# Criss-cross attention: row averages taken straight from the 128-pixel value groups, three planes kept in SBUF, column averages alone in the last stage

## Chip, cores and metric

The kernel runs on the 8 cores of one Trainium2 chip, one image of the batch on each core, with no exchange between cores. The metric is the device time of the slowest core in microseconds (us).

## The reference

Per image there are C = 512 channels on 96 x 96 pixels. Each pixel attends to its row and to its column (the pixel itself only once), with one softmax over both:

```python
q = einsum('nchw,oc->nohw', x, wq) + bq      # 64 channels
k = einsum('nchw,oc->nohw', x, wk) + bk      # 64 channels
v = einsum('nchw,oc->nohw', x, wv) + bv      # 512 channels
e_row = einsum('ncyx,ncyi->niyx', q, k)
e_col = einsum('ncyx,ncix->niyx', q, k)      # diagonal set to -1e30
attn  = softmax(concatenate([e_row, e_col], axis=1), axis=1)
a_row, a_col = attn[:, :w], attn[:, w:]
out = einsum('niyx,ncyi->ncyx', a_row, v) + einsum('niyx,ncix->ncyx', a_col, v)
return gamma * out + x
```

## The kernel before, in words

Every large product is made of float16 halves (hi and lo) with three matmuls for each float32 product. A block is 4 image rows, 384 pixels; there are 24 blocks (NB). The 512 channels are 4 chunks of 128 (CH). A value group is 128 pixels by 512 channels, 12 matmuls of 512 columns into one PSUM bank (`values`, L967), of which there are 3 per block, 72 in all. ScalarE keeps its hi half (`value_hi`, L554), VectorE its lo half (`value_lo`, L717), SyncE stores both to DRAM (`store_v`, L363) in a pixel-major tensor `v_dram`.

- **Blocks (0 to 170 us).** Per block: x is loaded (L504), scaled and split into halves (L519, L703), q and k are projected (L957), one value group is made, row energies (L981) and row exponentials (L545) are computed and stored to `row_exp_dram`.
- **Column energies (170 to 245 us).** 24 steps. GpSimd gathers columns of q and k (L475), VectorE copies k (`column_k`, L820), TensorE writes the negative diagonal (L1035) and the energies of four columns (L1039), VectorE takes their maximum (L834), every second step also subtracts it (L838), and sums (L824) the other steps. The remaining 48 value groups, two per block, are dealt over all later steps by `late_steps`. The x pixels for them are loaded again, 256 pixels of a block at a time, and split (`split_late_hi` L526, `split_late_lo` L710). `late_splits` puts the split of block b where the first late group of block b-2 is made.
- **Joint softmax (245 to 262 us).** Transposed statistics and a chain of 11 small VectorE operations, with value groups beside it on TensorE.
- **Weights (262 to 347 us).** 24 steps for column weights, then 24 for row weights: GpSimd multiplies by a factor (L480, L485), TensorE transposes (L1059, L1071), ScalarE and VectorE keep the halves. The last 27 or so value groups and the first loads of value tiles run here.
- **Averages (347 to 593 us).** 192 tiles: for each of the 4 chunks a tile of 4 rows and a tile of 4 columns, 24 times each. SyncE loads each tile from `v_dram` (`load_v`, L384, 96 partitions x 4 lines x 512 bytes), TensorE does 12 matmuls of 96 columns (L1086), VectorE (L924, L931, L934) or ScalarE (L665) adds it into one of two planes of 128 channels x 9216 pixels, GpSimd adds x for chunks 1 to 3 (L495), ScalarE's queue stores the output (L643, L656).

Each engine runs its instructions in the order written; semaphores (`s_...`) link them. SyncE's DMA instructions also wait and issue in the order written, so a wait in front of one DMA holds back all behind it. Loads of x are issued from ScalarE's queue, all else from SyncE's but the output.

Of the kernel before, what the change touches and what calls it, by code (L numbers as in the profile page):

```python
# [5 lines left out]
F32 = mybir.dt.float32  # L17
# [7 lines left out]
P = 128  # L25
CORES = 8
N, C, H, W = 8, 512, 96, 96
CQ = C // 8
# [15 lines left out]
XA = 4  # L44
LG = GR - 1
LATE_AT = P
LATE = BL - LATE_AT
XS = 3
VS = 4
VALUE_GROUPS = NB * GR  # L50
LATE_GROUPS = NB * LG
STEPS_W = 3 * NB + 2
STAT_STEP, COLW_STEP, ROWW_STEP = NB, NB + 2, 2 * NB + 2
V_MORE = 2
VE = 22 + V_MORE
RQ = 4
# [3 lines left out]

STEPS = [(g, row, j) for g in range(CH) for row in ((True, False) if g == 0 else (False, True)) for j in range(NB)]


def late_steps():


    joined = [0] * 2 + [STAT_STEP] * 2 + [STAT_STEP + 1] * 3 + [COLW_STEP]
    spread = [s for s in range(STEPS_W) if s not in joined]
    n = LATE_GROUPS - len(joined)
    return sorted([spread[i * len(spread) // n] for i in range(n)] + joined)  # L70


LATE_STEPS = late_steps()


def late_groups(step):

    for n in range(LATE_GROUPS):
        if LATE_STEPS[n] == step:
            yield n, n // LG, GR - LG + n % LG  # L80


def late_splits(step):

    for b in range(XS - 1, NB):
        if LATE_STEPS[(b - XS + 1) * LG] == step:
            yield b


def keepers():  # L90

    count, out = {"act": 0, "dve": 0}, []
    for g, row, j in STEPS:
        on_act = g > 0 and not row and j % 2 == 0
        engine = "act" if on_act else "dve"
        count[engine] += 1
        out.append((engine, count[engine]))
    return out


KEEPERS = keepers()


def tile_slots(own, more):


    slot, use, before, latest = [], [], [], {}
    for t in range(len(STEPS)):
        slot.append(t if t < own else slot[t - more])
        before.append(latest.get(slot[t]))  # L110
        latest[slot[t]] = t
        use.append(slot.count(slot[t]))
    return slot, use, before


def criss_cross(nc, x, wqkT, bqk, wvT, bv, gamma, out):
    ctx = ExitStack()
    with ctx:
# [7 lines left out]
        v_dram = nc.dram_tensor("v_dram", (CH, PX, 2 * P), F16, kind="Internal").ap()  # L126

        x_rows = x.rearrange("(c p) (b l) w -> b p c (l w)", p=P, l=L)
        x_chunk = x.rearrange("(c p) (b l) w -> c b p (l w)", p=P, l=L)
        out_chunk = out.rearrange("(c p) (b l) w -> c b p (l w)", p=P, l=L)  # L130
        x_wide = x.rearrange("(c p) (b l) w -> c b p (l w)", p=P, l=L * RQ)
        out_wide = out.rearrange("(c p) (b l) w -> c b p (l w)", p=P, l=L * RQ)
        v_cols = v_dram.rearrange("g (y x) e -> g y x e", x=S)
        v_rows = v_dram.rearrange("g (y x) e -> g x y e", x=S)

# [3 lines left out]
        wqk_hi = sb("wqk_hi", [P, CH, P], F16)  # L139
        wqk_lo = sb("wqk_lo", [P, CH, P], F16)  # L140
# [38 lines left out]
        x_late = sb("x_late", [P, 2, CH * LATE], F32)  # L179
        xh = sb("xh", [P, 2, CH, BL], F16)  # L180
        xl = sb("xl", [P, 2, CH, BL], F16)
        qk_all = sb("qk_all", [P, PX], F32)
        k_low = sb("k_low", [CQ, BL], F32)
        v_st = sb("v_st", [P, VS, CH, 2, P], F16)
        row_st = sb("row_st", [S, 2, BL], F32)
        colw_hi = sb("colw_hi", [S, S, S], F16)
        colw_lo = sb("colw_lo", [S, S, S], F16)
        roww_hi = sb("roww_hi", [S, S, S], F16)
        roww_lo = sb("roww_lo", [S, S, S], F16)
        kept = sb("kept", [P, PX], F32)  # L190
        col_exp = kept[0:S, :]
        sums = [(kept, qk_all)[g % 2] for g in range(CH)]
        sums_by_col = [t[:, :].rearrange("p (y x) -> p x y", x=S) for t in sums]
        v_in = sb("v_in", [P, 4 * BL], F32)
        col_more = sb("col_more", [P, 2 * BL], F32)
        v_more = sb("v_more", [P, V_MORE, L * 2 * P], F16)

        def addr(tensor):
            return nc.lookup_mloc(tensor).addr


        KEPT, X_BYTES = addr(kept), CH * BL * 4
        x_ring = [nc.alloc_sbuf_tensor_at(f"x_block{i}", [P, CH * BL], F32, offset=KEPT + i * X_BYTES)
                  for i in range(XA)]
        wv_in = nc.alloc_sbuf_tensor_at("wv_in", [P, CH * C], F32, offset=KEPT + XA * X_BYTES)
        wqk_in = nc.alloc_sbuf_tensor_at("wqk_in", [P, CH * P], F32, offset=KEPT + XA * X_BYTES + CH * C * 4)

        xh_late, xl_late = ([nc.alloc_sbuf_tensor_at(f"{name}_late{i}", [P, CH, LATE], F16,
                                                     offset=addr(t) + i * CH * LATE * 2) for i in range(XS)]
                            for name, t in (("xh", xh), ("xl", xl)))  # L210
# [12 lines left out]
        v_at += [addr(row_st)]
        v_at += [addr(v_more) + i * V_TILE for i in range(V_MORE)]
        assert len(v_at) == VE
        v_at += [addr(t) + i * V_TILE for t in (wv_hi, wv_lo) for i in range(CH * C * 2 // V_TILE)]
        v_at += [addr(v_st) + i * V_TILE for i in range(VS)]
        VT = len(v_at)
        V_SLOT, V_USE, V_BEFORE = tile_slots(VT, VT - stay)
        v_tile = [nc.alloc_sbuf_tensor_at(f"v_tile{i}", [S, L, 2, P], F16, offset=a) for i, a in enumerate(v_at)]  # L230
        res_at = [addr(x_late) + i * R_TILE for i in range(2 * CH * LATE * 4 // R_TILE)]
        res_at += [addr(t) + i * R_TILE for t in (xh, xl) for i in range(2 * CH * BL * 2 // R_TILE)]
        RT = len(res_at)
        res = [nc.alloc_sbuf_tensor_at(f"res{i}", [P, BL], F32, offset=a) for i, a in enumerate(res_at)]


        bank = [ctx.enter_context(nc.psum_tensor(f"bank{i}", [P, 512], F32)) for i in range(8)]
        qk_ps = bank[0][:, 0:BL]
        v_ps = [bank[1][:, :], bank[2][:, :]]
# [12 lines left out]
        b_ps = [bank[5 + i][:, 0:BL] for i in range(3)]  # L252

# [9 lines left out]
        s_wsc = sem("weights_scaled")  # L263
# [10 lines left out]
        s_xlate = [sem(f"x_late_loaded{i}") for i in range(2)]  # L274
# [13 lines left out]
        s_vst = [sem(f"v_stored{i}") for i in range(VS)]  # L288
# [20 lines left out]
        s_g = sem("g_ready")  # L309
        s_cw = sem("col_weight_ready")  # L310
# [3 lines left out]
        s_rin = [sem(f"row_exp_loaded{i}") for i in range(NB)]  # L314
# [36 lines left out]
        def _(sp):  # L351
# [764 lines left out]
```

## Time and profile before

| what | value |
|---|---|
| three runs | 595.17, 595.36, 642.5 us; median 595.36 us |
| profiled execution, slowest core | span 593.0 us (8 cores: 580.6 to 593.0 us) |
| median less that span | 2.4 us |
| TensorE, VectorE, ScalarE, GpSimd busy | 80%, 62%, 44%, 23% of the span |
| bytes moved | 134.93 MB, 228 GB/s over the span |

The profiled execution has no separate total of its own: the span is from its first to its last instruction, and 2.4 us is what the median of the runs has beside it. In the rows below, PE is TensorE, DVE VectorE, ACT ScalarE, POOL GpSimd, SP SyncE; a q behind a name is its instruction queue. PEclk 1.00 is a granted TensorE clock of 2.4 GHz, 0.50 is 1.2 GHz.

### The profile page before, as it was taken

How to read it: one execution, taken by the hardware profiler on the slowest of the kernel's cores; microseconds unless marked ns; L12 is line 12 of the kernel's file. 1: busy time of each engine (PE TensorE's matmuls, PEld its weight loads, DVE VectorE, ACT ScalarE, POOL GpSimd, SP SyncE). 2: the span in 40 equal slices, each digit the busy share in tenths (PEclk: the TensorE clock that was granted, in tenths of full speed). 3: DMA queues.
4: the chain of work that ended last, by engine and by line, in shares of the span. 5: the costliest groups of instructions: out<-in, count | busy, mean ns of one | idle time of the engine just before them, and what ended most of it. 6: DMA issues, size and time to landing. Idle time of an engine off the chain costs nothing.

```text
span 593.0 us, 10763 instructions; the slowest of 8 cores (580.6 to 593.0 us)
## 1 busy us (share of the span) xinstructions
PE 476.9 (80%) x4119; PEld 315.3 (53%) x4119; DVE 368.0 (62%) x578; ACT 258.9 (44%) x564; POOL 138.4 (23%) x160
## 2 busy tenths in 40 slices
PE   0499999999999999989999786485766677556943
PEld 0245555555555555445555476475655577445843
DVE  2778888888757788667774666582643237223632
ACT  0468787787866465455654461003400331013300
POOL 1000000000022231089740000000165107440275
PEclk9989999999999999999999987675965558555865
DMA  5547767776645434659989998999999999999997
GB/s 142 159 137 181 224 186 225 185 229 183 191 118 140 128 88 127 160 142 298 238 240 278 264 264 244 287 249 295 282 317 307 303 266 257 324 314 274 252 335 268
DMA packets 141890, 134.93 MB, mean 228 GB/s; under 512 B 8720, under 2 KB 130576, under 8 KB 141840
## 3 DMA queue, kind: packets, MB, share of 16 engines
q1 hardware_dynamic: 105264, 83.91, 50.6%
q10 hardware_dynamic: 36576, 50.34, 29.7%
q8 instruction: 33, 0.54, 0.4%
q14 instruction: 17, 0.14, 0.1%
HBM read 92.93 MB, written 41.29 MB: 226 GB/s over the span
## 4 chain that ended last, share of the span: by engine, by line
PE 50%; DMA 24%; DVE 9%; issue 5%; POOL 5%; SPq 3%; ACT 2%; ACTq 1%; POOLq 0%; DVEq 0%
PE bank L967 26%; DMA v_tile<-v_dram 16%; PE bank L957 8%; PE bank L1086 6%; DMA v_dram<-v_st 5%; POOL qk_all L495 4%; PE bank L981 3%; PE bank L1039 3%; DVE kept L931 2%; SPq L384 2%; DMA wqk_in<-in_wqkT 2%; ACTq L656 1%; DVE kept L924 1%; PE bank L1059 1%; DVE qk_all L924 1%
## 5 line engine op out<-in xcount | busy, mean ns | idle before, releaser
L1086 PE MATMUL bank<-colw_hi,v_tile 96*128 96x96 f16 x768 | 86.5, 254 | 42.1 <-DMA v_tile<-v_dram 33.0
L1086 PE MATMUL bank<-roww_hi,v_tile 96*128 96x96 f16 x768 | 75.3, 235 | 38.2 <-DMA v_tile<-v_dram 27.8
L1086 PEld LDWEIGHTS bank<-colw_hi,v_tile 96*128 96x128 f16 x768 | 74.1, 127 | 51.1 <-issue 30.7
L1086 PEld LDWEIGHTS bank<-roww_hi,v_tile 96*128 96x128 f16 x768 | 64.9, 115 | 46.1 <-issue 17.5
L495 POOL TENSOR_TENSOR qk_all<-res,qk_all 128x384 f32<-128x384 f32 x48 | 46.6, 996 | 168.4 <-DVE qk_all L924 147.5
L1086 PE MATMUL bank<-colw_lo,v_tile 96*128 96x96 f16 x384 | 80.8, 256 | 0.0
L967 PE MATMUL bank<-wv_hi,xh_late 128*128 128x512 f16 x192 | 73.0, 380 | 5.9 <-DVE v_st L717 5.9
L967 PE MATMUL bank<-wv_hi,xl_late 128*128 128x512 f16 x192 | 72.7, 379 | 0.0
L967 PE MATMUL bank<-wv_lo,xh_late 128*128 128x512 f16 x192 | 72.7, 379 | 0.0
L1086 PE MATMUL bank<-roww_lo,v_tile 96*128 96x96 f16 x384 | 69.8, 237 | 0.0
L475 POOL COPY qk_col<-qk_all 128x384 f32<-128x384 f32 x24 | 20.6, 866 | 205.0 <-ACT k_low L536 165.7
L665 ACT ACTIVATE qk_all<-bank,gbv,u_col 128x384 f32<-128x384 f32 x24 | 23.8, 1000 | 101.8 <-issue 41.5
L717 DVE SCALAR_TENSOR_TENSOR v_st<-bank,v_st 128x512 f16<-128x512 f32 x72 | 49.1, 682 | 25.4 <-ACT v_st L554 24.9
L554 ACT ACTIVATE v_st<-bank 128x512 f16<-128x512 f32 x72 | 42.8, 595 | 49.3 <-PE bank L967 49.2
L924 DVE SCALAR_TENSOR_TENSOR qk_all<-bank,u_row,qk_all 128x384 f32<-128x384 f32 x48 | 28.3, 615 | 32.6 <-PE bank L1086 32.2
L1086 PEld LDWEIGHTS bank<-colw_lo,v_tile 96*128 96x128 f16 x384 | 48.1, 125 | 0.0
L519 ACT ACTIVATE xh<-x_block,sc_tab 128x1536 f16<-128x1536 f32 x24 | 37.8, 1574 | 21.5 <-DVE sc_tab L699 21.5
L934 DVE TENSOR_SCALAR qk_all<-bank,u_col,gbv 128x384 f32<-128x384 f32 x24 | 22.2, 926 | 39.9 <-PE bank L1086 39.7
L1086 PEld LDWEIGHTS bank<-roww_lo,v_tile 96*128 96x128 f16 x384 | 43.5, 113 | 0.0
L703 DVE SCALAR_TENSOR_TENSOR xl<-x_block,sc_tab,xh 128x1536 f16<-128x1536 f32 x24 | 43.1, 1798 | 0.6 <-ACT xh L519 0.6
L710 DVE SCALAR_TENSOR_TENSOR xl_late<-x_late,sc_tab,xh_late 128x1024 f16<-128x1024 f32 x24 | 32.7, 1361 | 16.4 <-ACT xh_late L526 16.3
L924 DVE SCALAR_TENSOR_TENSOR kept<-bank,u_row,kept 128x384 f32<-128x384 f32 x48 | 27.3, 612 | 23.2 <-PE bank L1086 18.2
(133 smaller groups left out, 917.6 us busy)
## 6 DMA issues: line engine op xcount, KB each, us to landing
v_tile<-v_dram SPq DMA_DIRECT2D x192, 192.0 KB, 9.3
x_block<-in_x ACTq DMA_DIRECT2D x24, 768.0 KB, 6.8
v_dram<-v_st SPq DMA_DIRECT2D x72, 256.0 KB, 4.0
res<-in_x SPq DMA_DIRECT2D x72, 192.0 KB, 11.0
x_late<-in_x ACTq DMA_DIRECT2D x24, 512.0 KB, 5.3
out<-qk_all ACTq DMA_DIRECT2D x48, 192.0 KB, 6.5
kept<-in_x SPq DMA_DIRECT2D x6, 768.0 KB, 7.9
out<-kept ACTq DMA_DIRECT2D x6, 768.0 KB, 11.5
```

Of the source, the lines that this page charges most:

```text
L495: pool.tensor_tensor(part, res[n % RT][:, :], part, ALU.add).then_inc(s_added, 1)
L519: act.activation(xh[:, b % 2, :, :].rearrange("p c n -> p (c n)"), x_ring[b % XA][:, :], ACT.Copy, scale=sc_tab[:, b, 0:1]).then_inc(s_xh, 1)
L554: act.activation(v_st[:, q % VS, :, 0, :], v_ps[q % 2].rearrange("p (g c) -> p g c", g=CH), ACT.Copy, scale=1.0 / P_SCALE).then_inc(s_vhi, 1)
L665: act.activation(sums_by_col[g][:, j * L:(j + 1) * L, :], b_ps[t % 3].rearrange("p (l n) -> p l n", l=L), ACT.Identity, scale=u_col[:, 0:1 ...
L703: dve.scalar_tensor_tensor(out=xl[:, b % 2, :, :].rearrange("p c n -> p (c n)"), in0=x_ring[b % XA][:, :], scalar=sc_tab[:, b, 0:1], in1=x ...
L710: dve.scalar_tensor_tensor(out=xl_late[b % XS][:, :, :], in0=x_late[:, b % 2, :].rearrange("p (c n) -> p c n", c=CH), scalar=sc_tab[:, b, ...
L717: dve.scalar_tensor_tensor(out=v_st[:, q % VS, :, 1, :], in0=v_ps[q % 2].rearrange("p (g c) -> p g c", g=CH), scalar=1.0 / P_SCALE, in1=v_ ...
L924: dve.scalar_tensor_tensor(out=sums[g][:, at], in0=b_ps[t % 3], scalar=u_row[:, j:j + 1], in1=sums[g][:, at], op0=ALU.mult, op1=ALU.add).t ...
L934: dve.tensor_scalar(columns, by_col, u_col[:, 0:1], gbv[:, g:g + 1], ALU.mult, ALU.add)\
L957: last = pe.matmul(qk_ps, w[:, c, :], v[:, b % 2, c, :], start=c == 0 and i == 0, stop=c == CH - 1 and i == 2)
L967: last = pe.matmul(v_ps[q % 2], v[:, c, :], w[:, c, :], start=c == 0 and i == 0, stop=c == CH - 1 and i == 2)
L1086: last = pe.matmul(b_ps[t % 3][:, r * S:(r + 1) * S], v[:, r, half, :], a[:, j * L + r, :], start=i == 0, stop=i == 2)
```

## The change

Row averages no longer read row tiles of 96 partitions from DRAM in the last stage. They are taken from value groups of 128 pixels: the transposed row weights are laid out per group with zeros where a pixel belongs to another row (`row_pad`, `PIECES`), so three groups make the four rows of a block. This is done beside the value projection, in one stage that also makes the weights. Chunks 0 to 2 of x, bias and row averages stay in SBUF (`planes`); chunk 3 goes through four small buffers (`x_last`, X3 = 4) to `part_dram` and comes back. The last stage has 96 column tiles. Value groups: one per block in the block stage as before, 24 with the column energies and 4 about the softmax (`mid`, MID = 28), 20 in the new stage (`live`, LIVE = 20). Before the new stage, x for the mid groups is loaded 128 pixels at a time.

The core of the new code, with the stages that the prediction speaks of:

```python
PIECES = ((0, 0, 96, 0, 0), (1, 0, 32, 1, 96), (1, 32, 64, 2, 0), (2, 0, 64, 3, 64), (2, 64, 32, 4, 0),
          (3, 0, 96, 5, 32))

def mid_group(n):
    return (n, 1) if n < NB else (LIVE + n - NB, 2)

# ---- column energies, 24 steps i, and what each engine does in one ----
# tensor:  (value group NB + n needs s_xl of its split)
def mid_values(n):
    pe.wait_ge(s_xl, NB + n + 1)
    values(NB + n, xh_mid[n % XS], xl_mid[n % XS])
for i in range(NB):
    mid_values(i)
    ...
    last.then_inc(s_ec, 1)            # the column energies of step i
# scalar:
    value_hi(NB + i)
    ...                               # column exponentials, i even and i odd
    split_mid_hi(i + 2)
    if i + 3 < MID:
        load_mid(i + 3)
# vector:
column_k(0)
column_k(1)
split_mid_lo(1)
for i in range(NB):
    if i == 0:
        value_lo(NB)
    dve.wait_ge(s_ec, i + 1)
    ...                               # maximum, and for odd i the subtraction
    if i + 2 < NB:
        column_k(i + 2)
    if i > 0:
        value_lo(NB + i)
    if i % 2 == 0 and i >= 2:
        column_sum(i - 1)
    if i > 0:
        split_mid_lo(i + 1)

# ---- new stage: weights, live values, row averages ----
# sync:
def load_row_exp(b):
    if b >= 2:
        sp.wait_ge(s_rw, b - 1)
    sp.dma_start(row_in[b % 2][:, :], row_exp_dram[:, b, :]).then_inc(s_rin[b % 2], 16)
def load_x(b):
    ...
    if b >= X3:
        sp.wait_ge(s_part[b % X3], 16 * (b // X3))
    sp.dma_start(planes[:, :, b * BL:(b + 1) * BL], x_rows[b][:, 0:CH - 1, :]).then_inc(s_xlive[b % X3], 16)
    sp.dma_start(x_last[b % X3][:, :], x_rows[b][:, CH - 1, :]).then_inc(s_xlive[b % X3], 16)
def store_part(b):
    sp.wait_ge(s_rkept, CH * (b + 1))
    sp.dma_start(part_dram[:, b * BL:(b + 1) * BL], x_last[b % X3][:, :]).then_inc(s_part[b % X3], 16)
for b in range(NB):
    if b + 3 < NB:
        load_x(b + 3)
    if b + 2 < NB:
        load_v(b + 2, 0)
        load_v(b + 2, 1)
        if b + 2 >= LIVE:
            load_v(b + 2, 2)
    if 2 <= b + 2 < NB:
        load_row_exp(b + 2)
    if b + 1 < LIVE:
        store_v(b + 1, 2)
    store_part(b)
    ...
# gpsimd:
def weigh_rows(b):
    pool.wait_ge(s_rin[b % 2], 16 * (b // 2 + 1))
    ...
    for r, key, n, slot, to in PIECES:
        last = pool.tensor_scalar(row_pad[b % 2][:, slot, to:to + n], row_in[b % 2][:, r * S + key:r * S + key + n],
                                  row_factor[:, b * L + r:b * L + r + 1], None, ALU.mult)
    last.then_inc(s_rw, 1)
for b in range(NB):
    weigh_rows(b)
    weigh_cols(b)
# scalar:
for b in range(-1, NB):
    if b + 1 < NB:
        row_weights_hi(b + 1)
        col_weights_hi(b + 1)
    if b + 1 < LIVE:
        value_hi(value_order(b + 1, 2))
    if b + 2 < LIVE:
        split_live_hi(b + 2)          # two activations, 384 and 128 elements
    if b + 1 < NB:
        add_bias(b + 1)               # four activations of 384 elements
# vector:
for b in range(-1, NB):
    if b + 1 < NB:
        row_weights_lo(b + 1)
        col_weights_lo(b + 1)
    if b + 2 < LIVE:
        split_live_lo(b + 2)          # two operations, 384 and 128 elements
    if b + 1 < LIVE:
        value_lo(value_order(b + 1, 2))
    if b >= 0:
        for g in range(CH):
            keep_row_average(b, g)    # s_rkept
# tensor:
def row_average(b, g):
    if CH * b + g >= 3:
        pe.wait_ge(s_rkept, CH * b + g - 2)
    into = r_ps[(CH * b + g) % 3]
    for j in range(GR):
        v = v_tile[(GR * b + j) % TS]
        for i, (half, a) in enumerate(((0, 0), (0, 1), (1, 0))):
            last = pe.matmul(into[:, j * S:(j + 2) * S], v[:, g, half, :],
                             roww[b % 2][:, a, 2 * j:2 * j + 2, :].rearrange("p s n -> p (s n)"), ...)
    last.then_inc(s_ravg, 1)
for b in range(-1, NB):
    if b + 1 < NB:
        turn_row_weights(b + 1)       # waits s_rw: 6 transposes
        turn_col_weights(b + 1)       # waits s_cw: 4 transposes
    if b + 1 < LIVE:
        live_values(b + 1)
    if b >= 0:
        pe.wait_ge(s_rwlo, b + 1)
        ...                           # waits for the value tiles of block b
        for g in range(CH):
            row_average(b, g)

# ---- last stage: 96 column tiles, eight PSUM banks, 25 tile buffers ----
# sync:
sp.wait_ge(s_ravg, CH * NB)
for t in range(7, 21):
    load_col_tile(t)
for i in range(X3):
    sp.wait_ge(s_part[i], 16 * (NB // X3))
for t in range(21, TILES):
    if t == MOVED:                    # 48
        sp.wait_ge(s_ost[0], STORED)
    if t == MOVED + NB:
        sp.wait_ge(s_cavg, MOVED)
        ...                           # six loads of part_dram into plane_last
    load_col_tile(t)
# vector, per tile: one scalar_tensor_tensor into columns of the plane (as L931 before)
# scalar: when the 24 tiles of a plane are kept, six stores of 768 KB
```

## Rows read from the trace of the kernel before

**Rows 1.** The page: busy times, and the granted clock in 40 slices.

```profile
PE 476.9 (80%) x4119; PEld 315.3 (53%) x4119; DVE 368.0 (62%) x578; ACT 258.9 (44%) x564; POOL 138.4 (23%) x160
...
PEclk9989999999999999999999987675965558555865
```

**Rows 2.** Busy time by stage: stretch, us, each engine, PEclk, DMA share, GB/s.

```profile
33.00:170.00 137.00, 135.95 (x783) 72.06 (x784) 112.52 (x178) 107.35 (x277) 1.28 (x2) 0.99 0.68 189
170.00:245.00 75.00, 74.18 (x439) 41.24 (x438) 60.14 (x105) 42.69 (x143) 19.30 (x23) 1.00 0.47 126
245.00:262.00 17.00, 15.15 (x82) 7.67 (x80) 10.73 (x21) 7.98 (x14) 8.02 (x8) 1.00 0.61 160
262.00:347.00 85.00, 79.83 (x476) 44.49 (x476) 55.97 (x86) 46.20 (x83) 37.38 (x41) 1.00 0.92 256
347.00:593.00 246.00, 161.38 (x2304) 144.54 (x2304) 112.17 (x158) 44.39 (x42) 69.99 (x72) 0.64 0.99 285
```

**Rows 3.** Chain of waits, pieces in time: start, us, what.

```profile
306.71 2.59 PE bank L967 x12
...
371.39 10.36 DMA v_tile<-v_dram
...
407.83 7.73 PE bank L1086 x108
```

**Rows 4.** Timeline, TensorE and VectorE in a column-energy step: start, us, engine, line.

```profile
180.44 0.39 PE L967 MATMUL bank<-wv_hi,xh_late 128*128 128x512 f16 x1
...
180.54 0.55 DVE L834 TENSOR_REDUCE stats<-bank 96x4 f32<-96x384 f32 x1 [2.55 <-PE bank L1039]
...
182.10 0.69 DVE L717 SCALAR_TENSOR_TENSOR v_st<-bank,v_st 128x512 f16<-128x512 f32 x1
...
182.71 1.28 DVE L710 SCALAR_TENSOR_TENSOR xl_late<-x_late,sc_tab,xh_late 128x1024 f16<-128x1024 f32 x1
...
184.25 0.55 DVE L834 TENSOR_REDUCE stats<-bank 96x4 f32<-96x384 f32 x1 [0.26 <-PE bank L1039]
```

**Rows 5.** Groups by shape: busy us, mean ns, idle before.

```profile
L753 DVE SCALAR_TENSOR_TENSOR wqk_lo<-wqk_in,w_scale,wqk_hi 128x512 f16<-128x512 f32 x1 | 0.8, 752 | 0.4 <-ACT wqk_hi L560 0.4
...
L554 ACT ACTIVATE v_st<-bank 128x512 f16<-128x512 f32 x72 | 42.8, 595 | 49.3 <-PE bank L967 49.2
...
L924 DVE SCALAR_TENSOR_TENSOR qk_all<-bank,u_row,qk_all 128x384 f32<-128x384 f32 x48 | 28.3, 615 | 32.6 <-PE bank L1086 32.2
...
L480 POOL TENSOR_TENSOR kept<-kept,scratch 96x384 f32<-96x384 f32 x24 | 22.8, 983 | 25.5 <-DVE scratch L883 25.5
...
L475 POOL COPY qk_col<-qk_all 128x384 f32<-128x384 f32 x24 | 20.6, 866 | 205.0 <-ACT k_low L536 165.7
```

**Rows 6.** Timeline: a small GpSimd operation, and eight weight transposes on TensorE.

```profile
2.24 0.26 POOL L463 TENSOR_SCALAR_AFFINE_SELECT ident_bf<-ident_bf 96x96 bf16<-96x96 bf16 x1
...
255.96 0.83 PE L1059 MATMUL bank<-ident,kept 96*96 96x96 f32 x8
```

**Rows 7.** DMA issues, medians to landing: 40 to 160 us, then 450 to 480 us.

```profile
x_block<-in_x ACTq DMA_DIRECT2D x18, 768.0 KB, 6.7
v_dram<-v_st SPq DMA_DIRECT2D x20, 256.0 KB, 3.4
...
v_tile<-v_dram SPq DMA_DIRECT2D x26, 192.0 KB, 12.8
```

**Rows 8.** Stretches round gaps on TensorE, columns as in Rows 2.

```profile
325.90:329.30 3.40, 1.55 (x8) 0.75 (x9) 3.40 (x6) 1.88 (x5) 0.00 (x0) 1.00 0.93 261
...
363.00:366.00 3.00, 0.03 (x1) 0.03 (x2) 0.70 (x2) 1.58 (x1) 0.00 (x0) 0.50 0.94 262
366.00:373.20 7.20, 7.20 (x91) 7.20 (x92) 6.25 (x8) 0.00 (x0) 0.00 (x0) 0.50 1.04 302
...
382.00:386.70 4.70, 4.70 (x61) 4.70 (x60) 3.34 (x4) 0.00 (x0) 0.00 (x0) 0.50 1.06 273
384.00:393.00 9.00, 7.19 (x120) 6.47 (x117) 8.07 (x9) 0.00 (x0) 0.00 (x0) 0.84 1.06 276
```

More of the change, by code:

```diff
@@ L44 @@
 XA = 4
-LG = GR - 1
-LATE_AT = P
-LATE = BL - LATE_AT
+XM = 4
 XS = 3
-VS = 4
-VALUE_GROUPS = NB * GR
[L51 to L70, printed above, removed]
@@ L73 @@
[L73 to L98, printed above, removed]
@@ L101 @@
[L101 to L113, printed above, removed]
+TS = 9
+X3 = 4
+EXTRA = 4
+MID = NB + EXTRA
+LIVE = NB - EXTRA
+VALUE_GROUPS = NB * GR
+OUT_RQ = 4
+PIECES = ((0, 0, 96, 0, 0), (1, 0, 32, 1, 96), (1, 32, 64, 2, 0), (2, 0, 64, 3, 64), (2, 64, 32, 4, 0),
+          (3, 0, 96, 5, 32))
@@ new lines, with value_order, tile_slot, stores_from @@
+CS, CF = 25, 7
+TILES = CH * NB
+MOVED = 2 * NB
+def mid_group(n):
+    return (n, 1) if n < NB else (LIVE + n - NB, 2)
+def value_order(b, j):
+    if j == 0:
+        return b
+    if j == 1:
+        return NB + b
+    return NB + MID + b if b < LIVE else 2 * NB + b - LIVE
+def tile_slot(q):
+    return q % TS if q < NB + MID else (GR * (q - NB - MID) + 2) % TS
+def stores_from(slot, before):
+    return sum(1 for q in range(before) if tile_slot(q) == slot)
+def stored(q):
+    return 16 * (stores_from(tile_slot(q), q) + 1)
@@ L116, in criss_cross, with loads_to @@
+def loads_to(slot, b, j):
+    return sum(1 for bb in range(NB) for jj in range(GR) if (bb, jj) <= (b, j) and (GR * bb + jj) % TS == slot
+               and (jj < 2 or bb >= LIVE))
 def criss_cross(nc, x, wqkT, bqk, wvT, bv, gamma, out):
@@ L188, in criss_cross @@
[L188 to L196, printed above, removed]
+        X_BYTES, X_SLICE, T_BYTES, BLOCK = CH * BL * 4, CH * P * 4, CH * 2 * P * 2, BL * 4
@@ L230, in criss_cross, with at @@
[L230 to L237, printed above, removed]
+        def at(name, shape, dt, offset):
+            return nc.alloc_sbuf_tensor_at(name, shape, dt, offset=offset)
@@ new lines, in criss_cross @@
+        after = RING + PX * 4
+        fixed_late = [after + i * COL_T for i in range(CF - 4)]
+        assert after + (CF - 4) * COL_T <= ROWIN_AT + 2 * BLOCK and CS == CF + len(IN_PLANE)
+        slots = fixed + [RING + k * COL_T for k in IN_PLANE] + fixed_late
+        moved = fixed + [PLANE[0] + k * COL_T for k in IN_PLANE] + fixed_late
+        col_tile = [at(f"col_tile{i}", [S, L, 2, P], F16, a) for i, a in enumerate(slots)]
+        col_tile_moved = [at(f"col_tile_moved{i}", [S, L, 2, P], F16, a) if moved[i] != slots[i] else col_tile[i]
+                          for i, a in enumerate(moved)]
@@ new lines, in tile, with block_of, plane @@
+        def tile(t):
+            return (col_tile if t < MOVED else col_tile_moved)[t % CS]
+        def block_of(g, b):
+            return planes[:, g, b * BL:(b + 1) * BL] if g < CH - 1 else x_last[b % X3][:, :]
+        def plane(g):
+            return planes[:, g, :] if g < CH - 1 else plane_last[:, :]
+        low = [ctx.enter_context(nc.psum_tensor(f"bank{i}", [P, 512], F32)) for i in range(5)]
+        pair = ctx.enter_context(nc.psum_tensor("bank56", [P, 2, 512], F32))
+        bank7 = ctx.enter_context(nc.psum_tensor("bank7", [P, 512], F32))
@@ L309, in criss_cross @@
         s_g = sem("g_ready")
+        s_pad = sem("row_pad_cleared")
+        s_rin = [sem(f"row_exp_loaded{i}") for i in range(2)]
         s_cw = sem("col_weight_ready")
@@ L414, in _ @@
                         sp.wait_ge(s, 16 * NB // 2)
-                if COLW_STEP <= step < ROWW_STEP:
-                    load_row_exp(step - COLW_STEP)
-                if ROWW_STEP <= step < ROWW_STEP + VE:
-                    t = step - ROWW_STEP
-                    v_stored(early(t))
-                    for i in range(LG):
-                        v_stored(late(t * LG + i))
-                    load_v(t)
-                if step >= ROWW_STEP and (step - ROWW_STEP) % RQ == RQ - 1:
-                    load_first_x((step - ROWW_STEP) // RQ)
@@ L427, in _ @@
[L427 to L444 removed]
+                    load_row_exp(0)
@@ L674, in _ @@
+            for g in range(CH):
+                act.wait_ge(s_ckept, NB * (g + 1))
+                for i in range(NB // OUT_RQ):
+                    act.dma_start(out_wide[g, i], plane(g)[:, i * OUT_RQ * BL:(i + 1) * OUT_RQ * BL])\
+                        .then_inc(s_ost[g], 16)
         @block.vector
@@ L868, in _ @@
             assert done[0] == MAX_AT
-            ahead = [late(n) for n, _, _ in late_groups(STAT_STEP + 1)]
-            value_lo(ahead[0])
             dve.wait_ge(s_fexp, 2)
@@ L881, in _ @@
             assert done[0] == CHAIN
+            for n in range(NB + 2, MID):
+                split_mid_lo(n)
             dve.wait_ge(s_fT, 1)
@@ new lines, in _ @@
+            dve.wait_ge(s_rkept, CH * NB)
+            for t in range(TILES):
+                g, j = divmod(t, NB)
+                if t == (CH - 1) * NB:
+                    dve.wait_ge(s_pin, STORED)
+                dve.wait_ge(s_cavg, t + 1)
+                columns = plane(g).rearrange("p (y x) -> p x y", x=S)[:, j * L:(j + 1) * L, :]
+                dve.scalar_tensor_tensor(out=columns, in0=c_ps[t % 8].rearrange("p (l n) -> p l n", l=L),
+                                         scalar=u_col[:, 0:1], in1=columns, op0=ALU.mult, op1=ALU.add)\
+                    .then_inc(s_ckept, 1)
@@ L983, in row_energies @@
                 last.then_inc(s_er, 1)
-            def late_work(step):
-                for n, b, j in late_groups(step):
-                    pe.wait_ge(s_xl, late_x(b) + 1)
-                    at = slice(j * P - LATE_AT, (j + 1) * P - LATE_AT)
-                    values(late(n), xh_late[b % XS][:, :, at], xl_late[b % XS][:, :, at])
             pe.wait_ge(s_id, 3)
@@ L1092 @@
+                last.then_inc(s_cavg, 1)
 def kernel(**inputs):
```

583 lines of the change are left out of this document (283 added, 300 removed).

## The prediction, made before the changed kernel was run

> **What bounds the kernel now.** I read the page first, then busy time by stage, then the chain of waits, then the timeline of single steps. The page [rows 1] shows no engine that is full all along: TensorE is busy for 80% of the span, and its granted clock is at the top for some 24 slices of 40 and then goes up and down. The stages [rows 2] say why. Up to 347 us TensorE is the bound: 136.0 of 137 us busy in the block stage, 74.2 of 75 with the column energies, 79.8 of 85 with the weights, all at clock 1.00 or 0.99, with DMA share 0.47 to 0.92. From 347 to 593 us it is the DMA engines: share 0.99, 285 GB/s, while TensorE is 66% busy at a mean clock of 0.64. In the chain of waits [rows 3] the first part is value groups of 12 matmuls in 2.59 us, and the second has pieces such as 10.36 us of waiting for a value tile. So there are two regimes, and a change can win in the last 246 us by moving fewer bytes there. What it must not do is open gaps in the first 347 us.
>
> The median of the runs is 2.4 us above the profiled span of 593.0; I sum against the span and add 2.4.
>
> **Bytes.** Before 134.93 MB. Value loads go from 192 tiles of 192 KB (37.7 MB) to 52 groups of 256 KB and 96 tiles of 192 KB (32.5 MB), x from 50.3 to 45.2 MB; chunk 3 of the sums costs 4.7 MB out and 4.7 in. About 134 MB again, so the whole gain has to come from overlap.
>
> **Block stage.** The same instructions in the same order, but for smaller splits at its end: ends at 170 as before.
>
> **Column energies, the first cost.** In one step TensorE does a value group, the diagonal and the energies: from its first matmul at 180.44 to VectorE's start on the energies at 184.25 [rows 4], 3.81 us. In the old code the split halves of a late group are made two blocks ahead. In the new one VectorE first waits for the energies of step i, then does maximum, subtraction or column sum, k copy and value lo, and only then `split_mid_lo(i + 1)`; TensorE needs that split for the first instruction of step i+1. VectorE's part before the split takes 180.54 to 182.71 = 2.17 us [rows 4], the split of 512 elements 0.75 us [rows 5]: 2.92 us in which TensorE has nothing to do. The two run in turn: 3.81 + 2.92 = 6.73 us. Nothing covers it, since mid groups are all TensorE has here. The first two steps escape (their splits are made ahead): 7.5 us.
>
> Does the clock stand such a gap? A gap of about 1.85 us was held at 1.00 (1.55 us busy of 3.40); in a longer one it stood at 0.50 for the last 3.0 us and stayed so for 7.2 us after work came back, and for 4.7 us in another place [rows 8]. 2.9 us is nearer the longer one. I take the fall, with some 5.5 us at half speed once work is back, which costs 2.75: 9.5 us a step. The ends are 6.73 (no fall) and 2 x 3.81 + 2.92 = 10.5 (low all along). 22 steps x 9.5 = 209 (148 to 232). The stage ends at 170 + 7.5 + 209 = 386.
>
> **Softmax and the first live group.** Gap 2.9, group 2.6, transposes 0.5, VectorE's chain 5.9 (the 17 us stretch of [rows 2] holds the same chain), its next split 0.75, two groups 5.3, ten transposes 1.05 (eight take 0.83 [rows 6]), group 2.6: 21.6 us, so to 408.
>
> **The new stage, per block.** TensorE: 2.6 for a group, 1.05 for transposes, 36 matmuls of 192 columns. None such is in the trace; 96 columns take 7.73/108 = 72 ns and 512 take 216 [rows 3], I take 90 (192/512 of 216 is 81): 3.2, in all 6.9 us. DMA: 768 + 512 + 144 + 256 + 192 KB = 1.92 MB at 285 GB/s = 6.7 us. Neither is what sets the pace.
> Call T the end of live group b+1. Then come ScalarE value hi 0.75 with its start (0.595 [rows 5]), the next split hi in two pieces 1.0, VectorE split lo in two pieces 0.95, value lo 0.7, four keeps x 0.62 [rows 5] = 2.5: the sums of block b are kept at T + 5.9. TensorE waits for the first keep with the fourth row average (three PSUM banks), ends it at T + 4.85, and with transposes and the next group would be at T + 8.5. This hand-over alone makes 8.5 us a block.
>
> **The gate in SyncE's queue, the second cost.** `load_x(b + 3)` waits until the part of block b-1 has landed in DRAM, and behind it in the same queue stands `load_row_exp(b + 2)`, whose weights TensorE needs ahead of live group b+2. So, from the last keep of block b-1: the part's store 3.45 (256 KB takes 3.4 [rows 7]); the row exponentials land behind x and two value groups, 1.46 MB at 276 GB/s [rows 8] = 5.3, plus 2.5 of fixed time (3.4 less 0.95 for its bytes) and 0.4 of issue = 8.2; six GpSimd pieces 1.6 (0.26 each, the small operation of [rows 6]); column weights 0.98 [rows 5]; four transposes 0.42; the live group 2.6, and 2.0 more as TensorE has stood for some 3 us and comes back at the low clock; then 5.9 to the last keep of block b+1. Sum 25.15 us for two blocks, 12.6 each. The ends: landing 6.7 (an x block alone [rows 7]), pieces 0.87 in all (one pass over as many elements [rows 5]), clock held = 20.9, or 10.5 a block; landing 12.8 (a loaded queue [rows 7]), pieces 6 x 0.87 = 5.2, group at the low clock = 34, or 17 a block. I take values near the lower ends because the queue is drained each time by the wait itself.
> Block 0 after 7 us (415: no row average yet, 5.4 us by the same steps, 1.6 for the clock), 18 blocks x 12.6 = 227 (642), its keeps 5.9, five blocks without a live group but with a third value load, 9.4 each = 47: 695.
>
> The Trainium skill (DMA: Bandwidth & Descriptors, Issuing engines are not separate DMA queues) speaks for the new stage here: transfers from all queues share 16 engines, and starting them from several engines only saves the time to start them. Read so, moving the x loads from ScalarE's to SyncE's queue costs five issues, hidden; that is the rival of 751 us below. The order of waits within a queue is what the gate is made of.
>
> **The last stage.** 89 tiles of 197 KB after the first seven, 18.9 MB of output, 4.7 MB of part: 41.1 MB at 285 GB/s [rows 2] = 144. The first plane goes at VectorE's pace, about 1.0 us a tile (9 in 9 us [rows 8]), with tile loads running ahead. The last plane's 4.7 MB, 16.5 us, starts after its last tile. I take 140. Ends: 96 x 1.03 + 16.5 = 115, and 144 + 16.5 = 160. Against the 246 us of the old last stage this saves 106; 170 to 408 and 408 to 695 are 238 + 287 = 525 us where 177 were.
>
> **Sum.** 695 + 140 + 2.4 = 837; forecast 835 us, 40% slower.
>
> **Rivals.**
> (1) *The clock holds* through gaps near 3 us. For: the held gap in [rows 8]. Against: 2.9 is over one and a half times that one. Energies 148 instead of 209, blocks 11.6: 347 + 5 + 209 + 6 + 47 + 140 + 2.4 = 757. Chance 0.17.
> (2) *The gate is hidden*: row exponentials land in time, because the part's store and small loads are quicker than rows say. The block then takes 8.5: 408 + 7 + 153 + 6 + 35 + 140 + 2.4 = 751. Against: the landing would have to be 8 us shorter for two blocks. 0.14.
> (3) *Only the energies' gap is hidden*, gate as forecast: 24 x 3.81 = 91 instead of 216, so 710. 0.06.
> (4) *The other side, faster*: value groups, weights and row averages really overlap. Place: the two middle stages; price: 170 + 91 + 20 + 24 x 6.9 = 447, then 128, with 2.4 = 577. That is 18 below now, so it decides at a mean stall of 18/48 = 0.4 us for each energy step and block. The two chains above are 2.9 and some 5 us. 0.05.
> (5) *Worse*: landing and pieces at their upper ends, above 890. 0.05.
>
> **How the numbers follow.** My case has 0.53, with its own range 780 to 890. With (1), (2) and (3) inside, 705 to 890 leaves out (4), (5) and the tails of (2) and (3) that come with a held clock, under 2 in 10. 2% is about what a measurement of this kernel can tell from no change. Faster by over 2%: 0.05, rival (4). Within 2%: 0.01, between (4) and the rest. Slower: 0.94.
>
> **What would show it.** In the profile after: (a) in the energies, VectorE's split ends just before each value group starts, steps of 9 to 10 us (6.7 if the clock held), TensorE busy about two thirds; (b) in the chain of waits of the new stage, the part's store, then the row exponentials' load, then GpSimd, about 12.6 us a block, DMA share near 0.6; (c) SyncE's queue waits mostly at `load_x` for the part's store; (d) last stage 140 us, DMA share near 1. I am wrong if the split runs ahead of the energies, if GpSimd never waits for row exponentials, or if TensorE is over 90% busy between 170 us and the last stage.

## The result, and the profile after

| kernel | runs | median us | ratio to the kernel before, 95% interval |
|---|---|---|---|
| before | 5 | 596.35 (595.17 to 642.5) | |
| changed | 5 | 775.54 (771.31 to 795.93) | 1.2985 [1.2942, 1.3027] |

The change makes the kernel 30% slower. Forecast were 835 us, 40% slower, in a range of 705 to 890. Some executions are some per cent longer, with a lower granted clock on the cores of one die: the ratios, and the medians in the table of experiments, leave them out, and as the profiled execution of the changed kernel is one of them, it is read from core 2 of its undisturbed die, whose span is 775.7 us.

Busy time by stage on that core (stretch, us, each engine, PEclk, DMA share, GB/s) answers to [rows 2]:

```profile
33.00:170.00 137.00, 134.71 (x783) 71.62 (x782) 112.31 (x179) 107.08 (x277) 0.00 (x0) 1.00 0.66 188
184.00:338.50 154.50, 92.18 (x462) 45.46 (x460) 58.70 (x105) 46.49 (x141) 14.84 (x18) 0.92 0.30 86
338.50:371.00 32.50, 23.70 (x124) 12.04 (x124) 17.19 (x37) 14.23 (x29) 6.60 (x14) 0.89 0.52 149
371.00:625.00 254.00, 173.40 (x1273) 125.19 (x1273) 108.50 (x193) 95.61 (x186) 74.40 (x154) 0.82 0.54 166
625.00:775.70 150.70, 74.81 (x1152) 68.82 (x1152) 84.81 (x97) 0.00 (x0) 0.00 (x0) 0.64 0.93 278
```

The last stage fell from 246 to 151 us, as the change means it to. The two stages ahead of it lost more: TensorE is busy for 60% of the column energies and 68% of the new stage, with DMA share 0.30 and 0.54. No engine and no transfer fills them: the time is in waits, one behind the other.

The first and last maximum of the column energies on VectorE (xcount: shortest/median/longest ns, first and last start), then who waited for whom in the column energies, in the new stage, and in SyncE's queue in the new stage (us in total, times, longest; L1000 value groups, L1095 transposes of the row weights, L1118 row averages, L943 keeps of row averages, that is, their sums added into SBUF):

```profile
L873 DVE TENSOR_REDUCE stats<-bank x24: 542/553/555, 177.3 to 338.5; 96x4 f32<-96x384 f32 x24
```

```profile
PE bank L1000 <- DVE xl_mid L749: 65.3, 22, 3.0
...
ACT col_exp L676 <- DVE col_exp L877: 15.9, 10, 1.6
```

```profile
POOL row_pad L521 <- DMA row_in<-row_exp_dram: 181.6, 22, 15.5
...
PE bank L1095 <- POOL row_pad L521: 56.1, 16, 8.8
...
PE bank L1118 <- DVE planes L943: 24.2, 18, 1.9
```

```profile
SPq L351 <- DVE v_tile L765: 81.6, 18, 8.4
SPq L395 <- DVE x_last L943: 52.8, 22, 8.9
SPq L375 <- DMA part_dram<-x_last: 38.2, 17, 5.4
```

23 steps in 161.2 us are 7.0 us each, where [rows 4] had 3.7 with a group in the step. TensorE (L1000, value groups) waits 22 times, up to 3.0 us, for the split of L749.

The chain of waits through one and a half such steps (start us, us, what), and the granted clock in one of their gaps, 190 to 192 us:

```profile
204.90 0.67 DVE xl_mid L749
205.57 0.05 issue
205.61 2.76 PE bank L1000 x12
208.38 0.16 PE bank L1070
208.54 0.86 PE bank L1074 x8
209.40 0.02 issue
209.43 0.57 DVE stats L873
...
210.60 0.35 DVE k_col L858
...
210.99 0.69 DVE v_tile L765
211.68 0.67 DVE xl_mid L749
212.35 0.05 issue
212.39 2.76 PE bank L1000 x12
```

```profile
190.00:192.00 2.00, 0.00 (x0) 0.00 (x0) 1.97 (x4) 1.69 (x9) 0.00 (x0) 1.00 0.37 96
```

From 205.61 to 212.39 is one step of 6.78 us: TensorE 3.8, then VectorE 2.9, never side by side, and the clock held through this gap. It did not hold through all of them: of the 23 value groups of the energies 18 took 2.8 us or less, and five (at 183.80, 225.94, 235.31, 297.62 and 306.99 us) took 4.1 to 5.3 us.

The new stage in the timeline of SyncE's queue and of GpSimd, blocks b-1 to b+1 (L395 stores a part, L375 and L376 load x, L389 value tiles, L363 row exponentials, L351 stores the live group):

```profile
443.88 0.33 SPq L395 DMA_DIRECT2D part_dram<-x_last  x1
446.05 0.37 SPq L375 DMA_DIRECT2D planes<-in_x  x1
446.47 0.49 SPq L376 DMA_DIRECT2D x_last<-in_x  x1
447.06 0.92 SPq L389 DMA_DIRECT2D v_tile<-v_dram  x2
448.04 0.49 SPq L363 DMA_DIRECT2D row_in<-row_exp_dram  x1
456.46 0.36 SPq L351 DMA_DIRECT2D v_dram<-v_tile  x1
458.69 0.33 SPq L395 DMA_DIRECT2D part_dram<-x_last  x1
...
466.55 0.33 SPq L395 DMA_DIRECT2D part_dram<-x_last  x1
```

```profile
453.72 2.92 POOL L521 TENSOR_SCALAR row_pad<-row_in,scratch 96x96 f32<-96x96 f32 x6 [6.35 <-DMA row_in<-row_exp_dram]
456.61 0.83 POOL L528 TENSOR_TENSOR col_exp<-col_exp,scratch 96x384 f32<-96x384 f32 x1
```

The part of block b-1 is stored at 443.88; x can be asked for at 446.05, once it has landed; the row exponentials, fourth in line, are there at 453.72; GpSimd ends the weights at 457.44; the part of block b+1 is stored at 466.55. That is 22.67 us for two blocks, 11.3 each; the other pairs among blocks 0 to 18 took 21 to 26 us. It is the gate of the forecast, term by term. One sign of the forecast did not come: SyncE's queue does not wait mostly for the part to land (38.2 us at L375, 5.9 more at L374) but for VectorE, for the lo half of the live group (81.6) and for the last keep (52.8).

### The profile page after: what moved, and what is told of

It reads as the page before. It is cut to its first block, busy times and chain, and to the rows that moved or that the text cites. A ratio compares the mean times of both kernels' runs of the same rounds, so it can differ in the third digit from the quotient of the medians.

```text
span 794.0 us, 10461 instructions; the slowest of 8 cores (759.2 to 794.0 us)
## 1 busy us (share of the span) xinstructions
PE 546.8 (69%) x3879; PEld 340.9 (43%) x3879; DVE 407.1 (51%) x658; ACT 279.9 (35%) x662; POOL 105.2 (13%) x210
## 4 chain that ended last, share of the span: by engine, by line
PE 38%; issue 25%; DVE 14%; POOL 10%; DMA 10%; ACT 1%; ACTq 0%; POOLq 0%; DVEq 0%; SPq 0%
PE bank L1000 21%; POOL row_pad L521 8%; PE bank L990 7%; DMA col_tile<-v_dram 4%; PE bank L1022 3%; PE bank L1074 3%; DVE planes L967 3%; POOL col_exp L528 2%; DMA out<-planes 2%; DVE xl_mid L749 2%; DMA col_tile_moved<-v_dram 2%; DVE v_tile L765 2%; DVE plane_last L967 2%; PE bank L1155 2%; DMA wqk_in<-in_wqkT 1%
## 5 line engine op out<-in xcount | busy, mean ns | idle before, releaser
L1118 PE MATMUL bank<-roww,v_tile 128*128 128x192 f16 x864 | 82.5, 254 | 24.3 <-DVE planes L943 24.3
L1000 PE MATMUL bank<-wv_hi,xh_mid 128*128 128x512 f16 x112 | 51.8, 462 | 68.6 <-DVE xl_mid L749 68.6
L521 POOL TENSOR_SCALAR row_pad<-row_in,scratch 96x96 f32<-96x96 f32 (+1 forms) x144 | 62.8, 457 | 221.7 <-DMA row_in<-row_exp_dram 181.0
L1118 PEld LDWEIGHTS bank<-roww,v_tile 128*128 128x128 f16 x864 | 75.1, 101 | 33.5 <-DVE planes L943 28.3
L1155 PE MATMUL bank<-colw,col_tile 96*128 96x96 f16 x732 | 48.5, 238 | 37.2 <-DMA col_tile<-v_dram 32.9
L967 DVE SCALAR_TENSOR_TENSOR planes<-bank,u_col,planes 128x384 f32<-128x384 f32 x72 | 62.5, 958 | 17.6 <-PE bank L1155 17.5
L1095 PE MATMUL bank<-ident,row_pad 96*128 96x96 f32 x144 | 21.6, 301 | 59.7 <-POOL row_pad L521 59.7
L1155 PEld LDWEIGHTS bank<-colw,col_tile 96*128 96x128 f16 x732 | 43.6, 116 | 42.1 <-issue 30.8
L765 DVE SCALAR_TENSOR_TENSOR v_tile<-bank,v_tile 128x512 f16<-128x512 f32 x72 | 49.3, 685 | 18.6 <-ACT v_tile L615 17.9
L1000 PE MATMUL bank<-wv_lo,xh_mid 128*128 128x512 f16 x112 | 51.2, 457 | 0.0
L1000 PE MATMUL bank<-wv_hi,xl_mid 128*128 128x512 f16 x112 | 50.9, 454 | 0.0
L1000 PEld LDWEIGHTS bank<-wv_hi,xh_mid 128*128 128x128 f16 x112 | 12.4, 111 | 87.4 <-DVE xl_mid L749 72.5
L1095 PEld LDWEIGHTS bank<-ident,row_pad 96*128 96x128 f32 x144 | 17.1, 175 | 63.0 <-POOL row_pad L521 62.6
L943 DVE SCALAR_TENSOR_TENSOR planes<-bank,u_row,planes 128x384 f32<-128x384 f32 x72 | 40.5, 607 | 4.0 <-PE bank L1118 2.7
```

The lines of the kernel that those rows point to most:

```text
L521: last = pool.tensor_scalar(row_pad[b % 2][:, slot, to:to + n], row_in[b % 2][:, r * S + key:r * S + key + n], row_factor[:, b * L + r:b * ...
L765: dve.scalar_tensor_tensor(out=v_tile[tile_slot(q)][:, :, 1, :], in0=v_ps[q % 2].rearrange("p (g c) -> p g c", g=CH), scalar=1.0 / P_SCALE ...
L943: dve.scalar_tensor_tensor(out=block_of(g, b), in0=r_ps[(CH * b + g) % 3], scalar=u_row[:, b:b + 1], in1=block_of(g, b), op0=ALU.mult, op1 ...
L967: dve.scalar_tensor_tensor(out=columns, in0=c_ps[t % 8].rearrange("p (l n) -> p l n", l=L), scalar=u_col[:, 0:1], in1=columns, op0=ALU.mul ...
L1000: last = pe.matmul(v_ps[q % 2], v[:, c, :], w[:, c, :], start=c == 0 and i == 0, stop=c == CH - 1 and i == 2)
L1095: last = pe.transpose(rw_ps[:, slot // GR, slot % GR * S:(slot % GR + 1) * S], row_pad[b % 2][:, slot, :], ident[0:S, 0:S])
```

## The experiments

Ratios are to runs of the kernel before on the same chip as each experiment. Its medians there were 593.88 us (e1, e2, e3, e6), 593.23 (e4, e5, e7, e8) and 594.13 (e9, e10, two executions); beside the changed kernel it had 596.35. The changed kernel was not run again with the experiments, so a difference to it of 2 or 3 us says nothing. "Energies" is from the first to the last maximum, "new stage" from the first to the last keep of a row average, both in us in the trace of the slowest core; for the changed kernel the stage is 371.1 to 624.6 us on core 2, 253.5 us.

| kernel | median us | ratio, 95% interval | energies, 23 steps | new stage |
|---|---|---|---|---|
| changed | 774.95 | 1.2985 [1.2942, 1.3027] | 161.2 | 253.5 |
| e1 split ahead | 706.47 | 1.1888 [1.1659, 1.2116] | 87.8 | 261.7 |
| e2 row exponentials first | 714.36 | 1.2042 [1.1927, 1.2158] | 164.2 | 193.1 |
| e3 both | 639.21 | 1.0774 [1.0653, 1.0895] | 86.8 | 191.8 |
| e6 longer gap | 849.48 | 1.4327 [1.4129, 1.4525] | 229.3 | 259.8 |
| e4 six part buffers | 764.76 | 1.2876 [1.2806, 1.2947] | 161.3 | 244.5 |
| e8 hand-over alone | 771.9 | 1.2972 [1.2875, 1.3068] | 165.7 | 252.5 |
| e5 both, hand-over | 636.08 | 1.0713 [1.0672, 1.0755] | 88.5 | 193.2 |
| e7 row exponentials early | 642.11 | 1.0813 [1.0768, 1.0857] | 85.2 | 202.9 |
| e9 as e5, six buffers | 624.47 (two executions) | none | 87.3 | 180.6 |
| e10 as e7, six buffers | 606.89 | 1.022 [1.011, 1.033] | 85.1 | 164.1 |

### The split ahead of the wait (e1)

```diff
 for i in range(NB):
+    if i > 0:
+        split_mid_lo(i + 1)
     dve.wait_ge(s_ec, i + 1)
     ...
-    if i > 0:
-        split_mid_lo(i + 1)
```

> VectorE makes the lo split of the next value group before it waits for the energies of the step, not after; nothing else changes. Theory (the split behind the energies puts TensorE's 3.8 us and VectorE's 2.9 us in turn): 22 steps fall from about 6.8 to about 4.0 us, 62 us in all, so 775 becomes about 714, and TensorE's idle time before the value groups (68.6 us in the changed kernel) nearly goes. Rival (something else, such as ScalarE's exponentials and hi split, is as late as VectorE): under 20 us is won, over 755.

Measured 706.5 us, 69 less. The stage in busy times and a step in the chain of waits:

```profile
177.00:264.50 87.50, 85.08 (x482) 45.04 (x481) 65.22 (x113) 50.12 (x153) 16.70 (x20) 1.00 0.53 139
```

```profile
219.94 2.70 PE bank L1000 x12
222.63 0.16 PE bank L1070
222.80 0.85 PE bank L1074 x8
223.64 2.70 PE bank L1000 x12
```

TensorE alone is on the chain, 3.7 us from group to group, busy 85.1 of 87.5 us at clock 1.00. The stage gave back 73 us with the same instructions, so the place of this one instruction of VectorE was its whole stall. The new stage was 8 us longer in this trace than in that of the changed kernel (clock 0.80 against 0.82); why is not shown.

### Row exponentials first in the queue (e2), and both (e3)

```diff
 for b in range(NB):
+    if 2 <= b + 2 < NB:
+        load_row_exp(b + 2)
     if b + 3 < NB:
         load_x(b + 3)
     ...
-    if 2 <= b + 2 < NB:
-        load_row_exp(b + 2)
```

> The load of the row exponentials of block b+2 stands ahead of the load of x of block b+3 in SyncE's queue, so it waits neither for the part to land nor behind x and two value groups. Theory (the gate): the block goes from 11.3 us to the hand-over of 8.5, 18 blocks x 2.8 = 50 us and some 8 in the last five blocks: about 717. Rival (the hand-over between ScalarE, VectorE and TensorE, or the low clock, sets the pace anyway): under 15 us is won, over 760.

> Both edits of the two kernels above. Theory (two chains in different stages, each in series with the other): the gains add, 62 + 58 = 120 us, about 655, still slower than the kernel before by 10%. Rival (both are paid for again by DMA time in the middle or the last stage, which moves 134 MB in either case): over 690.

Measured 714.36 and 639.21 us: 61 and 136 less, against 58 and 120 expected. In e2 the new stage is 193 us, 8.4 a block, as long as the hand-over of the forecast (8.5):

```profile
373.00:565.70 192.70, 153.39 (x1273) 114.98 (x1273) 107.76 (x191) 94.85 (x185) 76.30 (x154) 0.94 0.74 221
```

The same bytes now move at 221 GB/s instead of 166. In e3 the gains of the parts add (69 + 61 = 130), so nothing of them was paid for again elsewhere.

The Trainium skill (DMA: Bandwidth & Descriptors, Issuing engines are not separate DMA queues) says that starting transfers from several engines only saves the time to start them. No run here moves a transfer to another queue, so none tests that. What e2 shows is beside it: no transfer changed its queue, and 61 us came from the order of waits within one.

### A longer gap (e6)

```diff
 def split_mid_lo(n):
     dve.wait_ge(s_xh, NB + n + 1)
+    if 2 <= n <= NB:
+        if n > 2:
+            dve.wait_ge(s_spare, 2 * (n - 2))
+        for i in range(2):
+            dve.scalar_tensor_tensor(out=spare[i][:, :, :], ...).then_inc(s_spare, 1)   # the same split
```

> The changed kernel with two more copies of the split of 512 elements (written to spare space) ahead of each split in the column energies: the gap on TensorE grows from 2.9 to about 4.3 us. Theory (the gap lies on the chain in full): 23 x 1.35 = 31 us more, about 806, if the granted clock stays where it was (0.94 on average in the stage). If the longer gap makes the clock fall in each step, up to 2.75 us a step on top, 60 us: about 865. Rival (the gap is not on the chain that sets the time): under 8 us more.

Measured 849.48 us, 74 more. The stage, and one step in the chain:

```profile
184.00:404.60 220.60, 130.46 (x461) 55.27 (x459) 86.52 (x147) 46.49 (x141) 14.77 (x18) 0.67 0.22 59
```

```profile
304.78 1.32 DVE spare L755 x2
306.10 0.67 DVE xl_mid L758
306.77 0.05 issue
306.82 4.90 PE bank L1009 x12
```

The step grew from 7.0 to 9.97 us: 1.35 by the added operations, 1.6 by the clock, whose mean fell from 0.92 to 0.67. The value group took 4.90 us here, where it took 2.76 in the changed kernel. So the gap is on the chain in full. With gaps of 2.9 us the clock was held in most steps; with 4.3 us it was lost in each: the 21 groups from 193.75 us on took 4.9 to 5.2 us. The granted clock in the group above is 0.50 from 306.8 to 310.8 us and 0.81 in the next us, so it came back within the group. The Trainium skill (TensorE: Matmul & The Clock Gate, What's actually happening) has the clock at either 1.2 or 2.4 GHz. The trace agrees: 4.90 us lie between the 2.76 us of a group at the high clock and the 5.30 of the slowest in the changed kernel.

### What else the gate is made of (e4, e8)

e4 has X3 = 6 for X3 = 4, nothing else. e8 changes VectorE's order alone:

```diff
+    if b + 1 < LIVE:
+        value_lo(value_order(b + 1, 2))
+    if b >= 0:
+        for g in range(2):
+            keep_row_average(b, g)
     if b + 2 < LIVE:
         split_live_lo(b + 2)
-    if b + 1 < LIVE:
-        value_lo(value_order(b + 1, 2))
     if b >= 0:
-        for g in range(CH):
+        for g in range(2, CH):
             keep_row_average(b, g)
```

> Chunk 3 goes through six small buffers instead of four, so the load of x of block b+3 waits for the part of block b-3, stored long before, and not for that of block b-1. The load of the row exponentials still stands behind x and two value groups, and all of them behind the wait for the keeps of block b-1 in the store ahead. Theory (the gate is the place in the queue, of which the landing of the part is one term of 2.2 us in some 22.7 for two blocks): 1.1 us a block, about 20 us, so about 755. Rival (the wait for the part is the whole gate): the block falls to 8.5 us, some 55 us, about 720.

> VectorE keeps the lo half of the live group and two row averages before the next lo split, not after it; the two chains stay. Theory (the last keep of a block is a term of the gate, and the hand-over itself is hidden beneath it): the last keep comes about 1 us sooner, counted once in two blocks, so 9 us at most, about 767. Rival (the hand-over sets the pace): 1.6 us a block or more, 30 us, about 745.

e4: 764.76 us, 10 less, where 20 were expected; its interval only just touches that of the changed kernel, and the new stage is 9 us shorter in the trace. The wait for the landing part is a small term of the gate, half of what I gave it, and not the gate. e8: 771.9 us, not to be told from the changed kernel (the intervals overlap), where up to 9 less were expected; the new stage 1 us shorter. While the gate stands, no gain from a quicker hand-over between the engines can be seen.

### After the gate (e5, e7, e9, e10)

e5 is e3 with e8's order. e7 is e5 with the row exponentials of block b+3 loaded ahead of the part of block b. e9 and e10 are e5 and e7 with X3 = 6.

```diff
     if b + 1 < LIVE:
         store_v(b + 1, 2)
+    if b + 3 < NB:
+        load_row_exp(b + 3)
     store_part(b)
```

> Both chains undone as in the third kernel (639), and VectorE's order as in the kernel above. Theory (with the gate gone the hand-over sets the block, now 8.3 us): TensorE's wait for the first keep (25.6 us) goes, the block falls to between 6.9 (TensorE's own work) and 7.3, 18 blocks x 1.0 to 1.4 = 18 to 25 us: about 617. Rival (GpSimd's wait for the row exponentials or the DMA engines take over at once): over 630.

> As the kernel above, and the row exponentials of block b+3 are loaded before the part of block b is stored, so their load waits for no keep at all. Theory (what is left of the gate is just short of TensorE's own work): 0 to 10 us better than the kernel above, 605 to 617. If it is the same within 3 us, TensorE or the DMA engines set the block by then and nothing of the gate was left.

> As the kernel with both chains undone and VectorE's new order (636), with six buffers for chunk 3. In the traces of the kernels without the gate SyncE's queue waits some 4.6 us a block for the part of block b-1 to land, and the row exponentials of the next block stand behind that wait again. Theory (the hand-over's gain was taken by this wait, that is by what is left of the gate): with six buffers nothing waits for a landing part, the block falls from 8.4 to 7.0 to 7.4 us, 20 to 28 us: about 612. Rival (the DMA engines, at share 0.77 with 222 GB/s in this stage, or GpSimd's pieces are what took it): over 628.

> As the kernel above, with the row exponentials of block b+3 loaded ahead of the store of the part of block b. Theory: within 5 us of the kernel above, since after six buffers the place of this load has slack left. Rival (the wait for the row exponentials was what remained): 8 us or more better than the kernel above.

My theory missed in all four. e5 and e7 came at 636.08 and 642.11 us where 617 and less were expected. TensorE's waits in the whole new stage of e3, then of e5:

```profile
PE bank L1118 <- DVE planes L943: 25.6, 18, 1.9
PE bank L1095 <- POOL row_pad L521: 12.9, 9, 4.1
```

```profile
PE bank L1098 <- POOL row_pad L521: 33.6, 16, 4.3
```

TensorE's wait for the first keep, 25.6 us, is gone, and its wait for the row weights is 21 us longer. The rest of the gain went into the clock: 0.90 in this stage where e3 had 0.95, and TensorE busy for 158 us where it was 153. SyncE's queue in e5, 296 to 489 us:

```profile
SPq L375 <- DMA part_dram<-x_last: 57.1, 17, 4.8
```

With four buffers the loads of x still wait for the part of block b-1: 3.2 to 3.4 us each in e2, e3 and e5, where it was 2.2 in the changed kernel, and 4.6 in e7. The store itself takes longer to land, in the median 4.0 to 5.3 us in these runs against 1.9. That other transfers are under way beside it, now that the queue is no longer drained, is a likely reason, but not tested. e7 only swaps the row exponentials with the store ahead of them; both still stand behind that load of x, and the stage became 10 us longer. With six buffers the wait is gone: the stage takes 180.6 us in e9, 7.9 a block, and 164.1 in e10, 7.1 a block. So the swap that cost 10 us with four buffers won 16 with six. e9 came at 624.5 us, between its theory (612) and its rival (over 628). e10's new stage:

```profile
293.00:457.00 164.00, 144.51 (x1283) 112.49 (x1280) 108.70 (x194) 96.37 (x188) 76.27 (x154) 0.97 0.90 260
```

TensorE is busy for 88% at clock 0.97, the DMA engines at share 0.90: here both bounds of the forecast, 6.9 and 6.7 us a block, are nearly reached. The rival of my e10 expectation won: the place of this load still had 16 us in it. Half of them are TensorE's wait for the row weights (26.0 us in e9, 18.1 in e10), half its busy time (153 and 145 us), as the clock was 0.91 in e9. With all of that, e10 is at 606.89 us and a ratio of 1.022 [1.011, 1.033], still slower than the kernel before by 1 to 3%, so no version of it here beats that one: from 170 us to its last stage it takes 287 us where the kernel before takes 177, and for the last stage 149 where that takes 246, 13 us more in sum.

## Why the prediction came out as it did

- **Direction and cause.** Both chains are there and both are on the path: e1 and e2 take them away one at a time for 69 and 61 us, e3 together for 136. Rivals (2), (3) and (4) needed a hidden gate or gap, and neither was. With both taken away e3 is at 639 us and the best version, e10, at 607, so rival (4), 577 us, would not have come even then.
- **Size.** 775.5 us lie in the stated range, but just below the range of my own case (780 to 890), and nearer to rival (1), the clock holds (757 us, chance 0.17), than to the 835 forecast. The waits were right; the price of the clock was not, and the wide range covered it.
- **Column energies: the step of the sum that failed.** I had 9.5 us a step, 209 for 22; measured 7.0. VectorE's 2.92 and TensorE's 3.81 were right (2.9 and 3.8). What was wrong was "I take the fall": of 2.75 us a step for the clock 0.2 to 0.3 came, at a mean clock of 0.92. [rows 8] had one held gap of 1.85 us and gaps of over 4 that were lost, and I put 2.9 with the second. Rival (1) was right for most of this stage: the group kept its 2.8 us in 18 of 23 steps, and a fall cost its two steps 3.9 us together (226 to 243 us). The cost, 48 us too much (338.5 measured, 386 forecast for the last energies), is most of the miss of 60.
- **Softmax to the first row average.** 29.6 us measured from 338.5 to 368.1, 29 forecast.
- **The gate.** 22.67 us for two blocks against 25.15. The part lands in 2.17 (3.45 forecast), the row exponentials 7.67 later (8.2), GpSimd's six pieces 2.9 (1.6), the column weights 0.8 (0.98), from there to the last keep of block b+1 9.1 (10.9: transposes 0.42, group 4.6, hand-over 5.9). The mechanism holds. Of its terms, the part's store was taken too dear, by the row of a larger transfer; so was the low clock, as the live group of this pair ran in 2.6 us at clock 1.00, though the mean of the stage is 0.82. The pieces were taken too cheap: a GpSimd operation on 96 x 96 elements took 0.53 us, twice the affine select of [rows 6] that I took for it. The stage took 257 us from 368.1 to the last keep, 280 forecast.
- **Matmuls of 192 columns.** In e10 36 of them take 3.13 us from the first start to the last end, but the next instruction starts 2.97 us after the first (386.58 and 389.55), so each costs 82.5 ns. I took 90, and 192/512 of 216, which I set aside, is 81.
- **Last stage.** 150.7 us against 140: 42 MB at 278 GB/s and share 0.93. I took 140 against the 144 of my own division and added nothing for the end. The DMA share is near 1 up to 750 us, then 0.28 to 761 us, while VectorE keeps the last tiles, since the last plane is stored only when it is complete; the store then takes the last 15 us, where I had 16.5.
- **Sum.** 835 - 48 (energies) - 23 (new stage) + 11 (last stage) = 775.

## What to carry to other kernels

When work is taken from one pipeline into another, walk each engine's order for one step and ask which instruction the next step's first instruction needs: a split written after the wait instead of before it cost some 70 us with no instruction added. In a DMA queue, a small load that gates an engine belongs ahead of the large ones and ahead of any wait for a store. And when one chain is cut, look for the next wait on the same queue before expecting the gain: e5 swapped one wait for another nearly as long, and only with two more edits, six buffers and the earlier row exponentials (e10), did the stage come near its bounds.

## What the runs showed of the hardware that I had not expected

TensorE idle for 2.9 us of every 6.8 kept a mean granted clock of 0.92, with slow value groups in 5 of 23 steps although the gaps were alike; idle for 4.3 us in each step, it had 0.67, with slow groups in all 21 steps from 193.75 us on (e6). So a gap long enough to lose the clock costs more than its own length: 1.35 us more of gap made the step 3.0 us longer.

GpSimd's scaling operations (L521) took 528 ns for 96 x 96, 457 for 96 x 64 and 375 for 96 x 32 elements, so by a straight line through the three, an estimate, about 300 ns of each do not depend on the size:

```profile
L521 POOL TENSOR_SCALAR row_pad<-row_in,scratch 96x96 f32<-96x96 f32 x48 | 25.3, 528 | 221.6 <-DMA row_in<-row_exp_dram 181.6 <-DVE scratch L920 40.0
...
L521 POOL TENSOR_SCALAR row_pad<-row_in,scratch 96x32 f32<-96x32 f32 x48 | 18.0, 375 | 0.0
```
